# Rounding arguments for FP8 quantisation: ScalarE's absolute value in place of two VectorE passes, in a four-layer kernel

**Trace summary.** How to read it: one execution, slowest core, us unless ns; L and a number is a source line. 1 busy time by engine, 2 the same in 40 slices (tenths; PEclk the granted TensorE clock), 3 DMA queues, 4 the chain that set the end, 5 groups by cost and what they waited for, 6 DMA issues and landing times.

```text
span 587.0 us, 8307 instructions
## 1 busy us (share of the span) xinstructions
PE 444.1 (76%) x1917; PEld 287.5 (49%) x1925; DVE 515.3 (88%) x974; ACT 191.5 (33%) x372; POOL 215.4 (37%) x257
## 2 busy tenths in 40 slices
PE   0787300888888888889277778898489889999995
PEld 0555200455555554556154556665255555556563
DVE  4999898599999999998857599889999998999985
ACT  5111500333333333333234224354326664432120
POOL 4532067475333333320654543528723322100000
PEclk9989555899999999999657799899799999999999
DMA  7993022122111111011779323222000000000000
GB/s 258 447 427 166 0 72 81 46 72 64 44 36 36 36 36 34 30 35 36 221 238 404 128 63 98 78 98 72 0 1 0 0 2 0 9 9 9 18 10 18
DMA packets 23300, 50.34 MB, mean 86 GB/s; under 512 B 3344, under 2 KB 16656, under 8 KB 22384
## 3 DMA queue, kind: packets, MB, share of 16 engines
q1 hardware_dynamic: 18336, 38.18, 17.8%
q0 software_dynamic: 3792, 10.88, 5.9%
q10 hardware_dynamic: 1152, 1.05, 0.5%
HBM read 37.52 MB, written 12.58 MB: 85 GB/s over the span
## 4 chain that ended last, share of the span: by engine, by line
PE 48%; DVE 16%; issue 10%; POOL 7%; DMA 2%; ACT 0%; DVEq 0%; POOLq 0%
PE psA L602 14%; PE psY L602 13%; PE psB L602 12%; PE psH L550 6%; DVE big L1347 2%; POOL slots L465 1%; POOL big L497 1%; POOL ek L450 1%; POOL v_cb L450 1%; DVE qs L1322 1%; PE psX L550 1%; DVE big L1354 1%; DVE qs L1332 1%; DVE big L1318 1%; DVE spare L1318 1%
## 5 line engine op out<-in xcount | busy, mean ns | idle before, releaser
L602 PE MATMUL psA<-big,xgT 128*128 (+3 forms) x217 | 85.6, 511 | 1.0 <-ACT xgT L904 1.0
L602 PE MATMUL psB<-big,xgT 128*128 (+3 forms) x224 | 83.5, 484 | 0.0
L602 PE MATMUL psY<-big,hT_b 128*128 (+3 forms) x288 | 69.3, 381 | 4.6 <-DVE x_tok L1503 2.9
L602 PEld LDWEIGHTS psY<-big,hT_b 128*128 128x128 f32 (+1 forms) x288 | 51.8, 190 | 11.8 <-issue 5.4
L904 ACT ACTIVATE xgT<-psX 128x256 f32<-128x256 f32 (+1 forms) x56 | 21.5, 384 | 106.5 <-PE psX L550 106.5
L602 PEld LDWEIGHTS psB<-big,xgT 128*128 128x128 f32 (+1 forms) x224 | 38.0, 170 | 37.3 <-issue 27.5
L414 POOL TENSOR_TENSOR acc<-acc,spare 128x256 f32<-128x256 f32 x21 | 16.2, 770 | 85.3 <-DVE acc L1151 85.3
L602 PEld LDWEIGHTS psA<-big,xgT 128*128 128x128 f32 (+1 forms) x224 | 35.4, 173 | 23.8 <-issue 16.5
L550 PE MATMUL psH<-ident,both_b 128*128 128x128 f32 x144 | 23.6, 282 | 25.5 <-issue 23.1
L1160 DVE RECIPROCAL acc<-acc 128x256 f32<-128x256 f32 x24 | 42.1, 1753 | 0.8
L1376 DVE TENSOR_TENSOR both_b<-both_b,psB 128x512 f32<-128x512 f32 (+1 forms) x40 | 24.7, 618 | 15.5 <-PE psB L602 11.7
(11 more groups left out here) (259 smaller groups left out, 1087.5 us busy)
## 6 DMA issues: line engine op xcount, KB each, us to landing
big<-w_in SPq DMA_DIRECT2D x3, 4096.0 KB, 32.7
big<-w_in SPq DMA_DIRECT2D x6, 704.0 KB, 9.1
slots<-r SPq DMA_DIRECT2D x4, 1024.0 KB, 12.1
xg<-slots SPq DMA_DIRECT2D x32, 128.0 KB, 2.0
ys<-y_b SPq DMA_DIRECT2D x24, 128.0 KB, 1.7
spare<-w3q_in POOLq DMA_DIRECT2D x12, 256.0 KB, 2.9
big<-w_in SPq DMA_DIRECT2D x3, 768.0 KB, 10.9
big<-w_in SPq DMA_DIRECT2D x6, 352.0 KB, 3.6
```

The source lines that it names most:

```text
L602: mm = pe.matmul(ps, a, b, start=(i == 0), stop=(i == len(terms) - 1))
```

**Starting point.**

| | before |
|---|---|
| median of 3 runs | 590.77 us (587.84 to 591.19) |
| span of the profiled execution (its own time) | 587.0 us |
| TensorE matmul (PE) busy | 444.1 us, 76% |
| VectorE (DVE) busy | 515.3 us, 88% |
| ScalarE (ACT) busy | 191.5 us, 33% |
| GpSimd (POOL) busy | 215.4 us, 37% |
| chain that ended last | PE 48%, DVE 16%, issue 10%, POOL 7%, DMA 2% |

**Computes.**

```python
def _L3_ffn_ref(x, gate_w, up_w, down_w):
    def _mx_dequant(t):
        rows, feat = t.shape
        blocks = t.reshape(rows, feat // _BLOCK, _BLOCK)
        max_abs = jnp.max(jnp.abs(blocks), axis=-1)
        scales = jnp.maximum(max_abs / _FP8_MAX, _EPS)
        q = (blocks / scales[..., None]).astype(jnp.float8_e4m3fn).astype(jnp.float32)
        return (q * scales[..., None]).reshape(rows, feat)
    def _mx_linear(x2d, w):
        return _mx_dequant(x2d) @ _mx_dequant(w).T
...
x = x + _L2_ffn_ref(_L2_cond_ref(x, ...), ...)
x = x + _L3_ffn_ref(_L3_cond_ref(x, ...), L3_ffn_gate_w, L3_ffn_up_w, L3_ffn_down_w)
```

**Change tried.** ScalarE makes the argument of the rounding: the absolute value of the divided element times 2^20, written as bf16. VectorE then adds max(argument, 1.5 * 2^14) in one pass and subtracts the same in another; `exponent` and `magic` are gone. Semaphores tell ScalarE that an array is divided and VectorE that the arguments are there. Weight units alternate between two buffers and two sets of scales, so that a unit is divided while GpSimd scales the one before. In layers 2 and 3 the addition of the down product stands right after the divisions, ahead of the rounding; in layer 2 a maximum on bf16 stands before GpSimd's rounding of the input tile.

```diff
-EXPONENT = 0x7F800000
-MIN_NORMAL = 2.0 ** -6
-ROUND = 1.5 * 2.0 ** 20
+ROUND = 2.0 ** 20
+LEAST_ROUND = 1.5 * 2.0 ** 14
 
...
         last2 = spare[:, 0:CH]
-        wt_a, wt_b = spare[:, 1024:1728], spare[:, 1728:2432]
+        wt = [spare[:, 1024 + i * WU:1024 + (i + 1) * WU] for i in range(2)]
+        wt_m = spare[:, 2048:2048 + WU // 2].bitcast(BF16)
+        wr, wr_m = spare[:, 1024:1024 + F2], spare[:, 1728:1728 + F2 // 2].bitcast(BF16)
         wq = sb("wq", [P, F2])
...
-        silu_w, h_w, h_q, q_a, q_b, hT_flat = (big[:, a1 + i * F3:a1 + (i + 1) * F3] for i in range(6))
+        silu_w, h_w, h_q, q_m, q_b, hT_flat = (big[:, a1 + i * F3:a1 + (i + 1) * F3] for i in range(6))
         hT_w = hT_flat.rearrange("p (j t) -> p j t", j=J3)
-        x_a, x_b = (w2_1[:, 0, 1 + i, :] for i in range(2))
+        x_b = w2_1[:, 0, 1, :]
+        x_m = w2_1[:, 0, 2, 0:CH // 2].bitcast(BF16)
+        h_m = q_m.bitcast(BF16)
 
...
-            def unit3_result(u):
+            def unit3_result(u, i):
 
                 pool.wait_ge(wq_rounded, u + 1)
                 pool.wait_ge(wq_turned, U2 + u)
-                blocks, s = (x.rearrange("p (b c) -> p b c", c=c) for x, c in ((wt_b[:, 0:WU], 32), (qs[:, 1, 0:WU // 32], 1)))
+                nb = WU // 32
+                blocks, s = (x.rearrange("p (b c) -> p b c", c=c)
+                             for x, c in ((wt[i], 32), (qs[:, 1, i * nb:(i + 1) * nb], 1)))
                 pool.tensor_tensor(wq[:, 0:WU].rearrange("p (b c) -> p b c", c=32), blocks,
                                    s.to_broadcast([P, WU // 32, 32]), ALU.mult).then_inc(wq_made, 1)
 
...
+                steps.link(pool.tensor_tensor(x_b, x_b, x_m, ALU.add))
                 pool.wait_ge(S23.xT_ps, t)
-                pool.tensor_tensor(xg[:, :], x_b, x_a, ALU.subtract).then_inc(S23.x_copied, 1)
+                pool.tensor_tensor(xg[:, :], x_b, x_m, ALU.subtract).then_inc(S23.x_copied, 1)
 
...
 
+            def abs_unit(n, src, dst):
+
+                act.wait_ge(wq_divided, n + 1)
...
-            step0(T0 - 2, lambda: keep_unit2(0))
-            step0(T0 - 1, lambda: keep_unit2(1), last=True)
+            abs_unit(0, wt[0], wt_m)
+            for u in (0, 1):
+                step0(T0 - 2 + u, lambda: keep_unit2(u), last=(u == 1))
+                abs_unit(u + 1, wt[0], wt_m)
...
 
-            def step1(t, unit=None, copy=None, keep=None, first=False, last=False):
+            def step1(t, unit=None, copy=None, keep=None, first=False, last=False, rounds=None):
 
                 keep_hT(S1, t - 1, hT_b, F1, first=first)
                 silu(S1, t, silu_b, F1)
+                if rounds is not None:
...
-            step1(1, lambda: keep_gu3(0), copy=3, first=True)
-            with act.Fori(2, AHEAD + 1) as t:
-                step1(t, lambda: keep_gu3(t - 1))
...
+            def abs_x(t):
+
+                act.wait_ge(x_divided, t + 1)
+                act.activation(x_m, x_b, ACT.Abs, scale=ROUND).then_inc(x_abs, 1)
+
+            def abs_h(t, F):
+
+                act.wait_ge(h_divided, t + 1)
+                act.activation(h_m[:, 0:F], q_b[:, 0:F], ACT.Abs, scale=ROUND).then_inc(h_abs, 1)
+
...
+            abs_x(0)
...
+            abs_x(1)
...
+            abs_x(2)
+            abs_h(0, F2)
...
-            def step(t, F_before, F_then, sigmoid=None, first=False):
+            def step(t, F_before, F_now, F_then, sigmoid=None, first=False, last=False):
...
                 keep_xT(S23, t + 1, dst=xT_h if F_then == F2 else xgT)
                 keep_hT(S23, t - 1, hT_h if F_before == F2 else hT_w, F_before, first=first)
                 silu(S23, t + 1, silu_w, F_then, scale=col(x_scale, t + 1) if F_then == F2 else 1.0)
...
+                if not last:
+                    abs_x(t + 2)
+                abs_h(t, F_now)
...
             act.wait_ge(S23.y_ps, 2 * TILES - 1)
-            for i in range(2):
+            halves = [slice(i * F3 // 2, (i + 1) * F3 // 2) for i in range(2)]
+            for i, c in enumerate(halves):
+                act.wait_ge(h_divided, 2 * TILES + i)
+                act.activation(h_m[:, c], q_b[:, c], ACT.Abs, scale=ROUND).then_inc(h_abs, 1)
+            for i, c in enumerate(halves):
                 act.wait_ge(S23.hT_ps, 2 * TILES + i)
-                c = slice(i * F3 // 2, (i + 1) * F3 // 2)
                 act.activation(hT_w.rearrange("p j t -> p (j t)")[:, c], psH[:, c], ACT.Copy).then_inc(S23.hT_sb, 1)
...
             class Quant:
-                def __init__(self, src, dst, a, b, q, size, least, kept_scale=None):
-                    self.src, self.dst, self.a, self.b, self.q = src, dst, a, b, q
+                def __init__(self, src, dst, m, b, q, size, least, kept_scale=None):
...
                 def divided(self):
                     return self.scaled(self.b, self.src, 2)
 
-                def exponent(self):
-                    return ts(self.a.bitcast(U32), self.b.bitcast(U32), EXPONENT, None, ALU.bitwise_and)
-
-                def magic(self):
-                    return ts(self.a, self.a, MIN_NORMAL, ROUND, ALU.max, ALU.mult)
-
                 def add(self):
-                    return tt(self.b, self.b, self.a, ALU.add)
+                    return stt(self.b, self.m, LEAST_ROUND, self.b, ALU.max, ALU.add)
 
                 def subtract(self):
-                    return tt(self.b, self.b, self.a, ALU.subtract)
+                    dst = self.b if self.s is None else self.dst
+                    return stt(dst, self.m, LEAST_ROUND, self.b, ALU.max, ALU.subtract, reverse1=True)
 
                 def result(self):
-                    if self.s is not None:
-                        return tt(self.dst, self.b, self.a, ALU.subtract)
                     return self.scaled(self.dst, self.b, 1)
 
-            def quantise(z):
+            def divide_by_scale(z, semaphore):
 
                 link(z.largest())
                 link(z.scale())
                 link(z.inverse())
-                link(z.divided())
-                link(z.exponent())
-                link(z.magic())
+                z.divided().then_inc(semaphore, 1)
+
+            def round_weights(z, n):
+
+                dve.wait_ge(wq_abs, n + 1)
                 link(z.add())
-                if z.s is None:
-                    link(z.subtract())
-
-            QUANT_STEPS = 8
...
             def quant2(u, first=False):
 
-                z = Quant(r3[:, bass.ds(u * WU, WU)], wq[:, 0:WU], wt_a[:, 0:WU], wt_b[:, 0:WU], qs, CH, None)
-                quantise(z)
+                z = Quant(r3[:, bass.ds(u * WU, WU)], wq[:, 0:WU], wt_m, wt[0], qs, CH, None)
+                divide_by_scale(z, wq_divided)
+                round_weights(z, u)
                 if not first:
                     dve.wait_ge(wq_turned, u)
...
-            def quant3(u, i, pair):
+            def quant3(u, i, pair, read, meanwhile):
 
                 dve.wait_ge(ld_raw3[i], 16 * pair + 16)
-                z = Quant(raw3[:, i, :], wq[:, 0:WU], wt_a[:, 0:WU], wt_b[:, 0:WU], qs, 32, 1e-30)
-                link(z.largest())
-                dve.wait_ge(wq_made, U2 + u)
-                link(z.scale())
-                link(z.inverse())
-                link(z.divided())
-                link(z.exponent())
-                link(z.magic())
+                nb = WU // 32
+                z = Quant(raw3[:, i, :], wq[:, 0:WU], wt_m, wt[i], qs[:, :, i * nb:(i + 1) * nb], 32, 1e-30)
+                dve.wait_ge(wq_made, read)
+                divide_by_scale(z, wq_divided)
+                meanwhile()
+                dve.wait_ge(wq_abs, U2 + u + 1)
                 link(z.add())
                 z.subtract().then_inc(wq_rounded, 1)
...
+            def h1_and_y(t):
+
                 h1(t, first=(t == 0))
-                quant3(t, t % 2, t // 2)
                 if 1 <= t <= AHEAD:
                     add_y(S1, t - 1, t - 1)
+
+            for t in range(AHEAD + 2):
+                quant3(t, t % 2, t // 2, U2 + max(t - 1, 0), lambda: h1_and_y(t))
             with dve.Fori((AHEAD + 2) // 2, U3 // 2) as pair:
-                steps.enter(pair - (AHEAD + 2) // 2, 2 * (QUANT_STEPS - 1))
+                steps.enter(pair - (AHEAD + 2) // 2, 2 * 4)
                 for i in range(2):
-                    h1(2 * pair + i)
-                    quant3(2 * pair + i, i, pair)
+                    quant3(2 * pair + i, i, pair, 2 * pair + (U2 + i - 1), lambda: h1(2 * pair + i))
...
-            quantise(last_up)
+            divide_by_scale(last_up, wq_divided)
+            round_weights(last_up, U2 + U3)
             finish(last_up, U2 + U3)
             dve.wait_ge(ld_rawd2, 16)
-            link(down_a.largest())
-            link(down_a.scale())
-            link(down_a.inverse())
+            dve.wait_ge(wq_made, U2 + U3 + 1)
+            divide_by_scale(down_a, wq_divided)
             h1(U3 + 1)
...
+            round_weights(down_a, U2 + U3 + 1)
             finish(down_a, U2 + U3 + 1)
...
```

(172 more changed lines are left out.)

1 line of the change is left out of this document (removed).

**Forecast.** VectorE was taken to bound most of the kernel's end, TensorE layer 3. Savings of 6.5 and 2 us against losses of 2, 8.5 and 0 to 1 us gave 2 us slower, 592.5 us; range 584 to 599 us.

**Outcome.** Change in run time: +1.4%.

The changed kernel takes 598.48 us (597.65 to 599.97) against 590.11 us, the medians of four executions of each: a ratio of 1.0145, with a 95% interval of 1.0115 to 1.0175. It is slower by 1.45%, 6.0 us above the predicted time and inside the range, while "within 1%" had been held likeliest.

The account below looks back on a forecast made before the run.

Parts of the forecast that it names:

- layer 2's weights rounded in the tail of layer 0, up to layer 1's start: Where layer 2's weights are rounded, before layer 1: 0 to 1 us lost.
- layer 1 paced by TensorE: Layer 1: without VectorE's two passes and waits between units, TensorE sets about 5.1 us a step; about 6.5 us saved.
- start of layer 2, VectorE alone: Around the start of layer 2, where VectorE works alone: another 2 us saved.
- layer 2 (tiles 0 to 7): Layer 2: removed passes return nothing; a small maximum behind the product wait costs five tiles about 0.4 us, 2 us lost.
- layer 3 (up to its tile 5): Layer 3: rounding starts behind the down product, 1.6 us for each of five tiles; with tiles at either end, 8.5 us lost.
- last two tiles: Very end: the two halves gain nothing, since ScalarE's arguments wait for the last product but one; no term in the sum.
- The rival: Follow-up runs' rival theory: the handover of arguments through ScalarE's queue is the price, wherever used; no chance given.
- The slower side: Layer 1: ScalarE's queue, held by waits for divided units, delays copies and the saving vanishes, 600 us; slower by over 1%: 0.30.

**Why the prediction had the mechanism right and the size too small.**

**The main cause.** The kernel became slower because the addition of the down product to the tokens was moved ahead of the rounding in VectorE's queue. With only that undone the changed kernel took 589.73 us in place of 598.48 us. With only that done to the kernel before, in the tiles whose next input is layer 3's, it took 600.05 us against 590.44 us. VectorE works its queue in order: in layer 3 it now waits 3.65 us for the down product of the tile before, though ScalarE's argument for the rounding is there 1.1 us before that product ends. The addition and the whole rounding (5.1 us from that product's end to the end of the last scaling) start only then. TensorE has 3.6 us of other work to cover that, so it waits, and a layer 3 tile takes 13.2 us in place of 11.4 us.

This is the largest part of what rounding the activations in the new way costs, and not all of it. With the change kept for the weights alone the kernel took 582.5 us, 16 us less than with all of it. Of these 16 us, 8.75 us go when the addition is moved back; the other 7.2 us stay.

The forecast was 592.5 us (590.77 plus 2 is 592.8), a sum of five terms, with the very end of the kernel put at nothing. By the starts of the same instructions in the two profiled executions they came out so:

| term | forecast, us | in the traces, us |
|---|---|---|
| layer 2's weights rounded in the tail of layer 0, up to layer 1's start | 0 to +1 | +1.8 |
| layer 1 paced by TensorE | -6.5 | -8.3 |
| start of layer 2, VectorE alone | -2 | -2.4 |
| layer 2 (tiles 0 to 7) | +2 | +4.9 |
| layer 3 (up to its tile 5) | +8.5 | +10.3 |
| last two tiles | 0 | +3.7 |

Where the first term's 1.8 us arise was not taken apart.

**Layer 1: right.** The forecast was that TensorE would set the pace at 5.1 us a step once VectorE's two passes and the wait between units were gone. It came to 4.9 us against 5.9 us before. With the change kept for the weights alone the kernel took 582.5 us, about 8 us less than before.

**Layer 3: right.** The forecast was that the rounding, put behind the down product, would end "1.9 us later than before" in a tile taken alone, and 1.6 us later in each of a row of tiles: measured 1.8 us a tile (13.2 against 11.4). The argument that the saved passes are worth nothing here held as well. VectorE's two removed passes turned into a longer wait: 3.65 us for the down product in the changed kernel, 2.04 us with the early addition alone.

**Layer 2: mis-sized.** The forecast had 2 us lost, five tiles at 0.4 us, since it took a new maximum on the input tile for the only thing put behind the wait for the down product. The traces show 4.9 us. In the first two tiles GpSimd's two passes on the input tile also start only behind that wait. And they then run beside VectorE's rounding passes and take 1.25 and 1.20 us; TensorE waited 1.55 us for them in one such tile. These tiles came 8.7 us apart, against 7.8 us before; with the addition moved back they came 7.5 us apart, and the two passes took 0.67 us each. In the next three tiles the place of the addition matters little: 8.6 us a tile, 8.46 us with it moved back, and 8.13 us both before and with only the weights using ScalarE. Most of what is lost there goes with the handover to ScalarE, which the forecast had left out for this layer: ScalarE makes the argument behind the silu, a table load of 1.28 us stands ahead of that silu, and with the addition moved back VectorE waits 2.08 us for the argument. In the last two tiles, whose next input is layer 3's, the early addition alone cost the kernel before 1.4 us.

**The last tile: the step that failed.** The last tile is rounded in two halves, and the prediction said that these would "gain nothing, since ScalarE's arguments wait for the last product but one"; the end was put at zero. The wait was seen, its price was not. Of the 3.7 us, 0.9 us arise in the tile before, where the addition stands early too, and 2.8 us behind it. The main part is that wait: with the arguments made ahead of it the first rounding addition came 1.9 us sooner, the span ended 3.1 us sooner, and the kernel took 595.94 us in one run. From the hidden transpose of the tile before to the end it then took 17.9 us, as in the kernel before, against 20.7 us in the changed kernel. TensorE's clock is a second part, whose share no run took apart. The granted clock, in the column behind the busy times, at the end of four kernels (the kernel before; after; the weight part alone; the addition moved back):

```profile
582.00:587.00 5.00, 1.99 (x8) 1.44 (x8) 0.42 (x1) 0.21 (x1) 0.00 (x0) 1.00 0.08 26
```

```profile
588.00:597.00 9.00, 5.64 (x19) 4.01 (x17) 0.42 (x1) 0.60 (x1) 0.00 (x0) 0.77 0.04 15
```

```profile
576.00:581.70 5.70, 2.90 (x8) 2.02 (x6) 0.42 (x1) 0.00 (x0) 0.00 (x0) 0.78 0.07 23
```

```profile
577.00:587.50 10.50, 7.08 (x18) 4.78 (x17) 0.42 (x1) 0.60 (x1) 0.00 (x0) 0.61 0.04 12
```

A stretch at 0.77 is a mix of TensorE's two levels, 2.4 and 1.2 GHz. The kernel with the weight part alone has the last tile of the kernel before, instruction for instruction, and its clock fell too, so the change's own order is not shown to be what lowers it. The first eight of the very last products took 3.78 us in the changed kernel and 1.99 us before. But they still took 3.59 us with the arguments made early, where the tail was no longer than before, so the lower clock alone does not explain the loss.

**The rival: out for layer 3, open elsewhere.** The rival was that the handover itself, an argument that has to come through ScalarE's queue, is the price. In layer 3 it is cheap: with the addition moved back, tiles come 11.56 us apart against 11.41 us. But that kernel is still 7.2 us behind the one in which only the weights use ScalarE, nearly as much as the place of the addition costs. By the traces some 2.6 us of that arise in the last tile, where the wait ahead of the last arguments stands in that kernel too, and 3.1 us in layer 2. How they split between the handover, GpSimd and TensorE's clock no run took apart.

**The chances.** "Within 1%" had been held likeliest, with 0.50; slower by over 1% had 0.30. The measured time lies only 0.5 us inside the range of 584 to 599 us. The slower side was named with another cause (ScalarE's queue eating layer 1's gain, 600 us). Layer 1's gain came in full; the time came near that figure for other reasons: the last tiles came 3.7 us, layer 2 2.9 us and layer 3 1.8 us above their terms.

**What to carry to other kernels.**

In an engine that works in order, an instruction that waits for the product that ends last belongs behind all work that does not need that product: look up in the trace what ends last, and put nothing behind it that could stand in front. Work taken off an engine counts only where that engine's last wait is shorter than the work; here the change was worth about 8 us where it rounds the weights and, by its reordering, cost more than that in the layers behind. When a pass is moved to another engine, follow that engine's queue too: an argument made behind a silu, or behind a wait meant for another instruction, arrives when they let it.

**What the runs showed of the hardware.**

ScalarE's absolute values came at no cost in tables: the kernel before and the changed one both have 25 table loads of 1,283 ns. The Trainium skill, "ScalarE: Activation LUTs" (Table sets: the hidden batching unit), says that cheap functions such as abs are in every set; the equal number of loads agrees. But a load that another function needs delays the argument where it stands ahead of it in ScalarE's queue: in layer 2, with the addition moved back, VectorE waited 2.08 us in a tile with such a load and 0.72 us in one without.

Reading one operand as bf16 did not shorten VectorE's rounding: a pass over 512 columns with max and add took 0.69 us at the end of the kernel, as did the fp32 addition that it replaces; on the weights the mean of 17 was 0.70 us for both. The bf16 maximum over 256 columns, with no second tensor, took 0.22 us.

A GpSimd pass over 256 columns took 0.67 us while VectorE was idle, 0.67 us where it began beside VectorE's addition to the tokens, which reads one of its two tensors from PSUM, and 1.25 us beside VectorE's rounding passes, which read both from SBUF. The Trainium skill, "SBUF — State Buffer" (SBUF: two separate sides), says that the two engines share one pair of ports, which a VectorE operation with two inputs in SBUF also needs, and that whichever starts first holds it for a whole instruction; the longer passes agree with a shared port, and no run here shows how it is granted.
